# Routing and running sums spread over five experts of a fused two-layer block

## What was changed

The vector engine's work beside the first chunk's gating products is dealt out anew. The best expert is found after unit 3 instead of 1 (a unit is half an expert's hidden columns), the second best after unit 5 instead of 3, and the running sums, one block after unit 3 before, become three pieces after units 6, 8 and 9. The routing weights come after unit 7 instead of 5, with the first two weighings; the third follows the scan of the own tokens. The sum of the others is transposed into bank 7 one expert later. The products of the sums start at expert 4 instead of 3 in the first chunk and stand behind the down product of the same step, and the products of the frequency filter move one expert later with them.

```diff
@@ -32,7 +32,7 @@
 TOK = NTL * P
 NX = NO + ST
 CHUNKS = ((0, 3), (3, 5))
-R_AT = (3, 2)
+R_AT = (4, 2)
 WARM = (10, 0)
 LN2_AT = 5
 QK_AT = E - 1
@@ -270,7 +270,7 @@
         var_ready, root_ready = sem("var_ready"), sem("root_ready")
         ln_ready, xn_ready, xno_ready, gsum_ready = sem("ln_ready"), sem("xn_ready"), sem("xno_ready"), sem("gsum_ready")
         xT_ps, gT_ps, xT_ready, xl_ready = sem("xT_ps"), sem("gT_ps"), sem("xT_ready"), sem("xl_ready")
-        scan_ready, z_ready = sem("scan_ready"), sem("z_ready")
+        carry_ready, scan_ready, z_ready = sem("carry_ready"), sem("scan_ready"), sem("z_ready")
 
         set1_ps, set1_sb, set2_ps, set2_sb = sem("set1_ps"), sem("set1_sb"), sem("set2_ps"), sem("set2_sb")
         bb_ready, g_ps, g_sb = sem("bb_ready"), sem("g_ps"), sem("g_sb")
@@ -520,11 +520,11 @@
                         S.activation(bqs[:, :], w1["bqk"][:, 0:HG], ACT.Copy, scale=SCALE).then_inc(identr_ready, 1)
                         act.wait_ge(identr_ready, 3)
                         S.activation(bl[:, 0, :], bqs[:, :], ACT.Identity, scale=e_["low"][:, 0:1]).then_inc(identr_ready, 1)
-                    if c == 0 and e == 6:
+                    if c == 0 and e == 7:
                         act.wait_ge(g_ps, 1)
                         S.activation(aT[:, :, :], bank[7][:, 0:2 * D].rearrange("p (k n) -> p k n", k=2), ACT.Copy,
                                      scale=1.0 / D).then_inc(g_sb, 1)
-                    if c == 1 and e == 0:
+                    if c == 1 and e == 1:
                         act.wait_ge(g_ps, 2)
                         S.activation(G[:, :], bank[7][:, 2 * D:3 * D], ACT.Copy).then_inc(g_sb, 1)
                     if c == 1 and e == LN2_AT:
@@ -568,12 +568,12 @@
             G_.tensor_tensor(gsum[:, 0, :], xst[:, NO, :], xst[:, NO + 1, :], ALU.add)
             link(G_.tensor_tensor(gsum[:, 1, :], xst[:, NO + 2, :], xst[:, NO + 3, :], ALU.add))
             G_.tensor_tensor(gsum[:, 2, :], gsum[:, 0, :], gsum[:, 1, :], ALU.add).then_inc(gsum_ready, 1)
-            low(2)
-            low(3)
+            for e in range(2, 6):
+                low(e)
             pool.wait_ge(rcount_in, 16)
             pool.wait_ge(scan_ready, 1)
             G_.tensor_tensor(z[:, 0:OWN], zs[:, 0:OWN], rcount[:, 0:OWN], ALU.mult).then_inc(z_ready, 1)
-            for e in range(4, E):
+            for e in range(6, E):
                 low(e)
 
             def masks_transposed():
@@ -734,14 +734,19 @@
                 link(V.tensor_reduce(tmp, hot, AX.X, ALU.max))
                 link(V.tensor_tensor(hot, hot, tmp.unsqueeze(2).broadcast_to(wide), ALU.is_equal))
 
-            def running_sums():
+            def others_sums():
 
                 dve.wait_ge(gT_ps, 1)
                 dve.wait_ge(g_const, 1)
-                link(V.tensor_tensor_scan(zs[:, OWN:TOK], ones[:, 0:NG], bank[5][:, 0:P], 0.0, ALU.mult, ALU.add))
-                link(V.tensor_tensor(carry[:, 0:1], zs[:, TOK - 1:TOK], e_["flag"], ALU.mult))
+                link(V.tensor_tensor_scan(zs[:, OWN:TOK], ones[:, 0:NG], bank[7][:, 0:P], 0.0, ALU.mult, ALU.add))
+                V.tensor_tensor(carry[:, 0:1], zs[:, TOK - 1:TOK], e_["flag"], ALU.mult).then_inc(carry_ready, 1)
+
+            def own_sums():
+                dve.wait_ge(carry_ready, 1)
                 V.tensor_tensor_scan(zs[:, 0:OWN], ones[:, 0:OWN], xnT[:, 0:OWN], carry[:, 0:1],
                                      ALU.mult, ALU.add).then_inc(scan_ready, 1)
+
+            def others_mean():
                 dve.wait_ge(scan_ready, 1)
                 link(V.tensor_tensor(carry[:, 1:2], zs[:, OWN - 1:OWN], e_["nflag"], ALU.mult))
                 dve.wait_ge(rcount_in, 16)
@@ -788,21 +793,30 @@
                     for j in range(2):
                         u = c * 2 * E + 2 * e + j
                         dve.wait_ge(sil_ready, u + 1)
-                        if u == 4:
-                            dve.wait_ge(y_ps, 1)
+                        if j == 0 and c * E + e >= 2:
+                            dve.wait_ge(y_ps, c * E + e - 1)
                         V.scalar_tensor_tensor(out=actT[:, e % 2, j, 0:n], in0=bank[2 * (u % 2) + 1][:, 0:n],
                                                scalar=b1[:, 2 + j, e:e + 1], in1=sil[:, u % 2, 0:n],
                                                op0=ALU.add, op1=ALU.mult).then_inc(h_used, 1)
                         if u == 1:
                             x_low(1)
-                        if u == 1:
+                        if u == 3:
                             best_one()
-                        if u == 3:
-                            running_sums()
+                        if u == 5:
                             second_best()
-                    if c == 0 and e == 2:
-                        routing()
-                        weigh(0, 0)
+                        if u == 6:
+                            others_sums()
+                        if u == 7:
+                            routing()
+                            weigh(0, 0)
+                            weigh(0, 1)
+                        if u == 8:
+                            own_sums()
+                            weigh(0, 2)
+                        if u == 9:
+                            others_mean()
+                    if c * E + e >= 4:
+                        weigh(*((c, e - 1) if e else (0, E - 1)))
                     if e == R_AT[c]:
                         dve.wait_ge(r_ps, c * 5 + 2)
                         dve.wait_ge(r_act, c * 2 + 1)
@@ -815,12 +829,10 @@
                         V.tensor_tensor(tri[:, cols[c]], tc[:, 0:n], bank[7][R:2 * R, 0:n], ALU.mult).then_inc(r_dve, 1)
                     if e == R_AT[c] + 2:
                         dve.wait_ge(r_ps, c * 5 + 5)
-                        dve.wait_ge(y_used, c * E + e - 1)
+                        dve.wait_ge(y_used, c * E + e)
                         V.tensor_tensor(x[:, lo:hi, :], x[:, lo:hi, :],
                                         bank[7][:, 0:n].rearrange("p (t d) -> p t d", d=D), ALU.add).then_inc(r_dve, 1)
                         dve.wait_ge(r_dve, c * 4 + 4)
-                    if c * E + e >= 2:
-                        weigh(*((c, e - 1) if e else (0, E - 1)))
                     if c and e == 0:
                         statistics2(0, 0, 1)
                     if c and e == 1:
@@ -966,8 +978,8 @@
 
             def others_sum():
                 pe.wait_ge(gsum_ready, 1)
-                pe.wait_ge(lg_used, 1)
-                pe.transpose(bank[5][:, 0:P], gsum[:, 2, :], ident).then_inc(gT_ps, 1)
+                pe.wait_ge(set2_sb, 1)
+                pe.transpose(bank[7][:, 0:P], gsum[:, 2, :], ident).then_inc(gT_ps, 1)
 
             def hidden(c, e):
                 n = width[c]
@@ -1146,16 +1158,6 @@
                         logits(e)
                     if c == 0 and e == 0:
                         transposes1(1)
-                    if e == R_AT[c]:
-
-                        if c == 0:
-                            pe.wait_ge(set2_sb, 1)
-                            pe.wait_ge(z_ready, 2)
-                        else:
-                            pe.wait_ge(r_dve, 4)
-                            pe.wait_ge(g_sb, 2)
-                        mm(bank[6][:, 0:n], LQ[:, 0:2 * R], xc).then_inc(r_ps, 1)
-                        mm(bank[7][:, 0:n], LK[:, 0:2 * R], zc).then_inc(r_ps, 1)
                     if e == R_AT[c] + 1:
                         pe.wait_ge(r_act, c * 2 + 1)
                         mm(bank[6][0:R, 0:n], LQ[:, 2 * R:3 * R], xc).then_inc(r_ps, 1)
@@ -1181,16 +1183,27 @@
                         pe.wait_ge(xn2T_ready, 1)
                         pe.wait_ge(wrepl_ready, 1)
                         wk.run(layer1, EARLY_STEPS)
-                    if c == 0 and e == 2:
-                        pe.wait_ge(scan_ready, 1)
                     if c == 0 and e == 1:
                         pe.wait_ge(set1_sb, 1)
+                    if c == 0 and e == 2:
+                        pe.wait_ge(lg_used, 1)
                     if e or c:
                         down(*((c, e - 1) if e else (0, E - 1)))
+                    if e == R_AT[c]:
+
+                        if c == 0:
+                            pe.wait_ge(set2_sb, 1)
+                            pe.wait_ge(z_ready, 2)
+                        else:
+                            pe.wait_ge(r_dve, 4)
+                            pe.wait_ge(g_sb, 2)
+                        mm(bank[6][:, 0:n], LQ[:, 0:2 * R], xc).then_inc(r_ps, 1)
+                        mm(bank[7][:, 0:n], LK[:, 0:2 * R], zc).then_inc(r_ps, 1)
                     if c == 0 and e == 1:
+                        folded()
+                    if c == 0 and e == 2:
                         others_sum()
-                        folded()
-                    if c == 0 and e == 6:
+                    if c == 0 and e == 7:
 
                         pe.wait_ge(pack1_in, 16)
```

(2 more changed lines are left out.)

## The computation

```python
xn = _layernorm(x)
# attention of layer 0: running sums over the sequence
counts = jnp.arange(1, T + 1)[None, :, None]
z = jnp.cumsum(xn, axis=1) / counts
fwd_r = Q @ V_b * jnp.cumsum(K @ W_b, axis=1)      # and inv_r, tri_r alike
x = x + (sum_fwd + alpha_bi * sum_inv + alpha_tri * sum_tri) / counts @ WO.T + ffn(xn)

def ffn(xf):                                       # E = 8 experts, K = 2
    logits = xf @ Wr + br
    topk_val, topk_idx = jax.lax.top_k(logits, 2)
    scores = softmax(topk_val)
    a, g = jnp.split(jnp.einsum('nd,edh->enh', xf, W1) + b1, 2, axis=-1)
    out_e = jnp.einsum('enh,ehd->end', silu(a) * g, W2) + b2
    return sum(out_e[topk_idx[k]] * scores[k] for k in (0, 1))
# layer 1: sparse attention and a filter in the frequency domain, then x + both
```

## The kernel as it stood

| | |
|---|---|
| time, median of 3 runs | 173.16 us (172.73 to 185.94) |
| span of the profiled execution, slowest core (its own time isn't listed apart from the runs) | 170.8 us |
| spans of the 8 cores | 165.9 to 170.8 us |
| PE, DVE, ACT, POOL busy | 153.9 (90%), 102.9 (60%), 83.7 (49%), 43.4 us (25%) |
| chain that ended last, by engine | PE 77%, DVE 13%, DMA 3% |
| ACT silu, L487, and DVE gating product, L793, mean of one | 526 ns, 548 ns |

### Its profile

The page is one execution under the profiler, slowest core; times in us unless marked ns, Lnnn a source line. Parts: engine busy times, 40 slices in busy tenths (PEclk is TensorE's granted clock), DMA queues, the critical chain, the costliest instruction groups (busy, mean ns, idle before and its releaser), DMA issues.

```text
span 170.8 us, 3077 instructions; the slowest of 8 cores (165.9 to 170.8 us)
## 1 busy us (share of the span) xinstructions
PE 153.9 (90%) x1086; PEld 129.0 (76%) x1086; DVE 102.9 (60%) x348; ACT 83.7 (49%) x171; POOL 43.4 (25%) x54
## 2 busy tenths in 40 slices
PE   2829999399999999979996989999999999999982
PEld 1528998287899999979874977878777787877741
DVE  0486249995465477887653887666575748475020
ACT  2116457143423834325915395566565754565740
POOL 7132052502359720380412152030210020000000
PEclk9999999879999999999978699999999999999998
DMA  4999910000000000000010005000003000000001
GB/s 121 240 321 274 338 50 6 0 0 0 2 4 0 0 0 4 0 0 2 4 46 0 0 19 132 9 0 0 4 4 77 4 0 0 0 4 0 0 0 65
DMA packets 3107, 7.39 MB, mean 43 GB/s; under 512 B 522, under 2 KB 1044, under 8 KB 2964
## 3 DMA queue, kind: packets, MB, share of 16 engines
q1 hardware_dynamic: 2640, 6.51, 13.2%
q10 hardware_dynamic: 452, 0.68, 1.2%
HBM read 5.75 MB, written 0.26 MB: 35 GB/s over the span
## 4 chain that ended last, share of the span: by engine, by line
PE 77%; DVE 13%; DMA 3%; issue 2%; ACT 2%; POOL 1%; DVEq 0%
PE banks L922 75%; DMA x_tok<-x_dram 3%; DVE junk L867 2%; DVE xn L678 1%; DVE gt L731 1%; PE banks L1113 1%; PE banks L930 1%; ACT experts L419 1%; DVE zs L743 1%; DVE actT L793 1%; DVE gt L722 1%; DVE ln L672 1%; DVE xst L678 1%; POOL ln L555 1%; DVE x_tok L904 0%
## 5 line engine op out<-in xcount | busy, mean ns | idle before, releaser
L867 DVE CUSTOM_DVE_ANT_0 junk<-banks,mask 128x384 f32<-128x384 f32 x64 | 32.7, 554 | 10.3 <-PE banks L922 9.7
L922 PE MATMUL banks<-xh,W1s 128*128 128x384 f32 (+1 forms) x128 | 35.6, 353 | 3.1 <-DVE actT L793 2.9
L487 ACT ACTIVATE sil<-banks,pack 128x384 f32<-128x384 f32 (+1 forms) x32 | 16.6, 526 | 24.3 <-PE banks L922 24.3
L922 PEld LDWEIGHTS banks<-xh,W1s 128*128 128x128 f32 x128 | 25.4, 214 | 3.9 <-issue 3.3
L419 ACT ACTIVATE experts<-banks 128x512 f32<-128x512 f32 x32 | 19.0, 598 | 18.6 <-PE banks L922 18.6
L793 DVE SCALAR_TENSOR_TENSOR actT<-banks,pack,sil 128x384 f32<-128x384 f32 (+1 forms) x32 | 17.2, 548 | 10.2 <-ACT sil L487 10.0
L922 PE MATMUL banks<-xl,W1s 128*128 128x384 f32 (+1 forms) x64 | 21.7, 339 | 0.0
L922 PE MATMUL banks<-experts,actT 128*128 128x128 f32 x160 | 20.4, 275 | 0.0
L922 PEld LDWEIGHTS banks<-experts,actT 128*128 128x128 f32 x160 | 19.6, 192 | 0.7
L922 PE MATMUL banks<-experts,vaug 128*32 128x128 f32 (+1 forms) x256 | 15.4, 335 | 0.3 <-ACT experts L419 0.2
L780 DVE SCALAR_TENSOR_TENSOR x_tok<-banks,w,x_tok 128x128 f32<-128x128 f32 x40 | 11.8, 345 | 5.4 <-PE banks L922 4.8
(11 more groups left out here) (187 smaller groups left out, 249.8 us busy)
## 6 DMA issues: line engine op xcount, KB each, us to landing
experts<-experts_dram SPq DMA_DIRECT2D x8, 384.0 KB, 13.6
pack<-pack_dram SPq DMA_DIRECT2D x1, 1028.0 KB, 16.2
W1s<-ks SPq DMA_DIRECT2D x8, 80.0 KB, 2.1
pack<-pack_dram SPq DMA_DIRECT2D x1, 594.5 KB, 10.1
rcount<-rcount_dram ACTq DMA_DIRECT2D x1, 320.0 KB, 10.5
kz<-ks SPq DMA_DIRECT2D x4, 80.0 KB, 2.1
x_tok<-x_dram ACTq DMA_DIRECT2D x1, 256.0 KB, 5.8
x_tok<-x_dram SPq DMA_DIRECT2D x1, 256.0 KB, 5.6
```

Of the source, the lines that this page charges most:

```text
L487: S.activation(sil[:, u % 2, 0:n], bank[2 * (u % 2)][:, 0:n], ACT.Silu, bias=b1[:, j, e:e + 1]).then_inc(sil_ready, 1)
L867: V.tensor_tensor_reduce(junk[:, 2 * (n % 2) + m, :].rearrange("p (k n) -> p k n", k=3), scores[:, :, m * P:(m + 1) * P], mask1[:, tile, : ...
L922: return pe.matmul(o, l, r_, start=first, stop=last, **k)
```

## On the chip

Run time went up by 2.2%.

The changed kernel takes 176.16 us (median of 4 runs, 175.57 to 176.82) against 173.24 us before; the ratio is 1.0223, 95% interval 1.0172 to 1.0275. It isn't the quotient of these two medians, which is 1.0169, just under the interval, so the loss is 2.9 us by the medians and 3.8 us by the ratio.

The account below looks back on a forecast made before the run. TensorE was taken to bound this part, except at its stop at expert 3 of the first chunk. 173.2 + 2.3 (6.7 against 4.4) + 1.8 = 177.3; with the other side at 174, it predicted 177.0 us, range 173.4 to 180.0.

Parts of the forecast that it names:

- the first stop: Before expert 2's down product, first chunk: TensorE waits for weighing 0, estimated 5.2 us idle, 3.9 if VectorE is on time.
- the second stop: At the products of the sums, beyond expert 3's down product: waiting for late own scan, mean and VectorE work, 1.8 us.
- a late arrival: VectorE reaches expert 3's work late, with silu held behind the tanh: 5.2 us idle instead of 3.9.
- The low clock behind it: After the new idle time before expert 2's down product: TensorE's products lose the same 1.5 us at the low clock.
- the old stop: Before expert 3's hidden products, first chunk: 2.91 us idle plus low clock, some 4.4 us, which the change removes.
- The prediction's other side: Routing beside idle GpSimd: faster short operations, new stop about 3.5 us, mean in time, ending at 174; no separate chance.
- the later place of the products of the sums: Products of the sums at expert 4: follow-up rival that crowding later experts costs by itself, 175 us or more; no chance.
- The sum: Whole kernel: 173.2 us before, plus losses of 2.3 and 1.8, gives 177.3 us.

## Afterwards

### Why the prediction was right

**The main cause.** The change took one stop of TensorE away and made two others in the same chunk, 6.7 us together against 2.9. Before, TensorE stood for 2.9 us ahead of expert 3's hidden products, waiting for a gating product. After, it stands for 4.7 us ahead of expert 2's down products, waiting for the first weighing (VectorE adds a down product to x under its routing weight, which frees the bank), and 2.0 us ahead of the products of the running sums with layer 0's folded weights, waiting for the mean that they read. With routing and the first weighing put two gating products earlier, the first stop fell to 2.6 us and the ratio to the kernel before from 1.022 to 1.003; with the scan of the own tokens put earlier as well, the second stop went too and the ratio was 0.997 (0.991 to 1.003). These two positions on VectorE are the loss: with these moved alone and the rest of the change in place, it is gone.

**The first stop was named and sized.** The prediction read it from program order: the down products of expert 2 write the bank of expert 0's, so they wait for weighing 0, and that weighing now stood behind a gating product which needs the hidden products issued just before. A VectorE that comes free earlier can't remove a wait of that form; it is at least silu, gating, routing and weighing in a row, which the forecast put at 3.9 us. It added 1.3 us for a late arrival, because ScalarE holds the silu behind the tanh of the routing: 5.2. The trace has 4.67. The silu did begin behind that tanh (30.09, tanh at 29.46); what the forecast didn't name is the scan of the others' sum, 0.41 us, just ahead of the second gating product, and routing took 1.43 us instead of 1.84.

**The low clock behind it.** The forecast was 1.5 us, taken from the same loss behind the old stop. With dummy products in the stop the clock stayed at 1.00 behind it on all eight cores, and the work there took 3.53 us instead of 5.06: 1.5 us in the trace. The time fell by 0.5% only (ratio 1.0169 instead of 1.0223), with overlapping intervals, so the share that reaches the end isn't settled.

**The second stop.** The products of the sums were said to wait for the late scan of the own tokens, the mean made from it and the work of VectorE between. The forecast was 1.8 us; the slowest core has 2.02, the eight cores 1.5 to 2.0. The scan stood behind a gating product though VectorE had been idle for 3.95 us just ahead of that; put into the idle time alone, it left no wait, and the ratio was 1.0085 (1.0013 to 1.0157).

**The rivals.** The prediction's other side was that GpSimd would be idle beside the routing operations, the new stop shrink to 3.5 us and the mean come in time. GpSimd wasn't idle: its subtraction ran from 31.72 to 32.98 beside the first of them, which took 0.74 us (1.15 before, 0.16 for the one behind it). The stop was 4.67 us and the mean late. What did meet an idle GpSimd is the second-best search, 3.4 us before (28.92 to 32.30) and 1.5 after (27.88 to 29.42); this saved little of the stop, because silu, gating, routing and weighing still follow the end of expert 3's hidden products in a row. Before, the search began beside such a subtraction:

```profile
28.70 1.43 POOL L559 TENSOR_TENSOR W1s<-experts,W1s 128x512 fp32r<-128x512 f32 x1 [4.05 <-ACT W1s L376]
...
28.92 1.27 DVE L722 SCALAR_TENSOR_TENSOR gt<-gt,lg 128x40 f32<-128x40 f32 x1
```

That the later place of the products of the sums is the loss fell: with that part alone the kernel took 172.67 us, a ratio of 1.0025 (0.9987 to 1.0062). It isn't free on TensorE, though: the down products of expert 2 then waited 0.8 us for the first weighing, which the products of the sums had covered before.

**The sum.** By the slowest core's rows it is 4.67 + 1.5 + 2.02 - 4.4 = 3.8 us against 4.1 forecast (the old stop counts 4.4: 2.9 us and 1.5 for the clock), and 2.2% of 173 is 3.8 us. The medians differ by 2.9 us only; the prediction, 177.0, was 0.8 us above the measured 176.16. That it came so close is in part luck. The first stop was forecast 0.5 us too long and the second 0.2 too short. The 4.4 us credited for the old stop hold for the six of eight cores that lost the clock behind it; on the other two it cost its 2.9 us. And one gain was left out: from expert 1's hidden products to expert 2's it takes 5.6 us after, and 6.2 to 7.3 before; 0.6 us of that shows on the cores whose clock was full in both. Before, TensorE transposed the sum of the others there, 0.2 us late for GpSimd on three cores, and now it does so an expert later; what else the gain is made of isn't traced. By the medians of the cores the sum is the same 3.8 us: 1.1 less there, 4.5 more from expert 2's hidden products to the second chunk's (31.9 to 36.4), and 0.4 more in the second chunk, into which a step of the filter's products moved.

### What to carry to other kernels

When side work of one engine is spread between the steps of another, follow every buffer that the side work frees: work put behind step n must not free a bank that step n's own engine needs before step n+1, or the two engines wait for each other in turn. Look for the idle time of the side engine that the new order leaves (here 3.95 us just ahead of the late scan): what could have run there and doesn't is the next stop. A stop of TensorE is priced with the low clock behind it, where the traces show one: here 1.5 us behind the 4.7 us stop, where the clock fell on all eight cores, and nothing on the cores that kept it behind a shorter stop.

### What the runs showed of the hardware

TensorE's clock fell behind some stops and not behind others of the same length. Behind the 2.9 us stop of before six of eight cores lost time to it (4.7 us from expert 3's hidden products to expert 4's on two cores, 6.0 to 7.6 on the others); with the products of the sums alone put later, the clock fell on five of eight behind a stop of 3.0 to 3.2 us, though four of these lost at most 0.3 us on the other three, which kept the clock and waited 0.8 us there for the first weighing. Behind 4.7 us all eight lost time (9.4 to 9.6 us, against 8.4 with the stop filled). Behind the 2.6 us stop it was two of eight with the first weighing alone put earlier (34.0 us against 32.4 from expert 2's hidden products to the second chunk's) and three of eight with the scan put earlier as well (31.7 against 30.4). Behind the 2.0 us stop of the changed kernel it was one of eight. Where it fell, the level was half of full, 1.2 GHz, as behind the 4.7 us stop in this stretch of a run with the scan alone put earlier:

```profile
36.00:40.00 4.00, 4.00 (x16) 4.00 (x15) 2.07 (x4) 0.58 (x1) 1.27 (x1) 0.50 0.00 0
```

The Trainium skill, "TensorE: Matmul & The Clock Gate", section "What's actually happening", names the same two levels, 1.2 and 2.4 GHz; the trace agrees with its 0.50 and 1.00.

A VectorE operation of 128x40 elements took 1.27 us instead of 0.20 when it met a GpSimd subtraction of 1.27 us, and ended with it (30.78 to 32.05 beside 30.72 to 31.99). The Trainium skill, "SBUF — State Buffer", section "SBUF: two separate sides", calls the pair of ports that the two engines share "an **exclusive lock**, not a bandwidth split", held for a whole instruction; these two rows agree. This was in the kernel with the first weighing put earlier. It fell on the last routing operation, and the 1.07 us lost there are more than the 0.8 us by which the stop, 2.6 us, was longer than the 1.8 expected.
